# Softmax reciprocals moved ahead of the routing work, and VectorE instead of GpSimd multiplying the probabilities by them

## The chip, the cores and the metric

The kernel runs on one core of a Trainium2 chip. The core has TensorE (matrix products; PE in the profile), VectorE (DVE), ScalarE (ACT), GpSimd (POOL) and SyncE (SP), each with its own instruction stream; they wait for one another on semaphores. The metric is the device time of the whole program in microseconds (us), as the median of several runs.

## What is computed

Thirty-two sequences of 128 tokens of width 256 go through two layers of gated cross attention, each followed by a mixture of experts. Cut to what matters here:

```python
x = x + tanh(g_xattn[0]) * xattn0(layernorm(x), ctx, bias)   # 16 heads of 64
x = x + tanh(g_ffn[0])   * moe0(layernorm(x))                # 64 experts, top 4
x = x + tanh(g_xattn[1]) * xattn1(layernorm(x), ctx)         # scores clipped to +-11
x = x + tanh(g_ffn[1])   * moe1(layernorm(x))                # 8 experts, top 2

# inside both xattn, per sequence and head
scores = q @ k.T * scale            # 128 x 128
attn   = softmax(scores, axis=-1)   # exp(scores) / sum
out    = attn @ v
```

## The kernel before, in words

The program has six phases one after the other: setup, attention of layer 0, experts 0, attention of layer 1, experts 1, combine. The change touches only the function `attention`, which is built twice, once for each layer. Everything is float32; the projections use a split into a high and a low part with three products each.

`attention` handles the 32 sequences in 16 groups `g` of two. A group's softmax work is cut into 8 units `u` of four heads of one sequence (a tile of 128 x 512 scores). One group takes four steps `w` = 0 to 3, and a step starts two units (2w and 2w+1). Each engine has a function `step(g, w, ...)` with its own instructions in a fixed order, written out by hand; nothing reorders them, and an engine waits at an instruction until its semaphores are reached. The first four and the last groups are written out, the ones between run in a loop of two groups. After the last group two more passes of four steps finish what lags behind.

A unit goes through this pipeline:

- TensorE `scores`: q times k into `psS`, two units at a step's start.
- VectorE `read_scores`: adds the bias and takes the extreme per row (layer 0), or clips (layer 1), into the buffer `S` (four deep).
- ScalarE `exponentials`: exp in place; in layer 0 the sums come along with it.
- VectorE `invert`: the sums (layer 1 reduces them here) and the reciprocal `rz` (L876). The unit it handles is one behind.
- GpSimd `normalise`: multiplies `S` by `rz`, 128 x 512 (L489).
- TensorE `turn_probs`: transposes `S` into `psT` (L1086), two units behind; ScalarE `evac_probs` copies it out; TensorE `weigh_values` multiplies by v. After every fourth unit `project_out` (L1123) multiplies by the output weights.

In between, the same streams carry other work. TensorE projects k, v and q of the next group in twelve jobs (two `EARLY` and one `LATE` job per step). It transposes the context of group g+2 in w = 3 into the bank `psM`, from which ScalarE (`evac_ctx`) copies it to `plain`; `project_out` in w = 3 writes into the same bank and waits for that copy.

The routing for the experts runs one or two groups behind. In w = 1 VectorE does `route_choose` (g-2), then `update_x`; in w = 2 `route_moments` (g-1), `route_norm` (g-1, which needs the reciprocal deviation `rrs` that GpSimd makes in `route_rstd`), `route_read` (g-2) and the chain `route_slots` (g-2). `route_read` (L841 in layer 0, L843 in layer 1) takes counts out of `psM`; TensorE's `router_inputs` (g-1, transposes of `a_rxn`) writes the same bank later in w = 2 and waits for it through `s_sel`:

```python
            def router_inputs(g, par):
                pe.wait_ge(s_rxn, at(g, 1, 1))
                pe.wait_ge(s_x, at(g, GT, GT))
                if begun(g, 1):
                    pe.wait_ge(s_sel, at(g, 1, 0))
                transposes(rxn[:, par], s_rtx)
```

GpSimd also issues the indirect transfers: `scatter` of the routed rows (8 per group in layer 0, 4 in layer 1; it waits for `route_slots`), and in layer 1 `gather` of the experts' rows (8 per group), and computes the small reciprocal deviations (`rstd_of`, `context_rstd`, `route_rstd`).

Of the kernel before, what the change touches and what calls it, by code (L numbers as in the profile page):

```python
# [26 lines left out]
P = 128  # L27
# [132 lines left out]
def attention(nc, t, d, layer):  # L160
# [19 lines left out]
    with ExitStack() as stack:  # L180
# [155 lines left out]
        def run(eng, step, before):  # L336
# [16 lines left out]
            for g in (NG, NG + 1):  # L353
                for w in range(WG):
                    step(g, w, g % 2, False, False)

# [69 lines left out]
        def _(pool):  # L426
# [32 lines left out]
            def scatter(g, par, part):  # L459

                if part == 0:
                    pool.wait_ge(s_slot, at(g, 1, 1))
                    if isinstance(g, int) and g == 0 and first:
                        pool.wait_ge(s_zero[0], 16 * 2 * UG)
                    settle(pool)
                for n in range(part * SC, min(part * SC + SC, GT * K)):
                    i, k = n // K, n % K
                    g_.indirect_dma_start(out=buf, out_offset=bass.IndirectOffsetOnAxis(  # L468
                        ap=disp[:, par, i, k:k + 1], axis=0), in_=rxn[:, par, i], in_offset=None,
                        bounds_check=buf.shape[0] - 1, oob_is_err=False).then_inc(s_out[par], 16)  # L470
# [14 lines left out]
            def normalise(g, u):  # L485
                if has(g, u, 1):
                    pool.wait_ge(s_rz, at(g, RZ * UG, RZ * u))
                    s = S[:, (u - 1) % 4]
                    g_.tensor_tensor(s, s, rz[:, (u - 1) % 2, :].unsqueeze(2).broadcast_to([P, HU, P]), ALU.mult  # L489
                                     ).then_inc(s_norm, 1)  # L490

            def step(g, w, par, proj, prep):
                if w == 2 and routed(g, 1):
                    route_rstd(plus(g, -1))
                normalise(g, 2 * w)
                if w == 0 and not first and begun(g, 1) and has_group(g, 2):
                    gather(plus(g, 2), 2)
                    gather(plus(g, 2), 3)
                if w == 1 and not first and prep:
                    context_rstd(plus(g, 2))  # L500
                if w == 2 and routed(g, 2):
                    scatter(plus(g, -2), par, 0)
                if w == 3 and routed(g, 2):
                    scatter(plus(g, -2), par, 1)
                if w == 3 and prep:
                    rstd_of(plus(g, 2), 0)
                normalise(g, 2 * w + 1)
                if w == 3:
                    if not first and prep:
                        rstd_of(plus(g, 2), 1)  # L510
                    if routed(g, 2) and 2 * SC < GT * K:
                        scatter(plus(g, -2), par, 2)
                    if not first and has_group(g, 3):
                        gather(plus(g, 3), 0)
                        gather(plus(g, 3), 1)
# [27 lines left out]
        def _(act):  # L543
# [86 lines left out]
            def step(g, w, par, proj, prep):  # L630
# [3 lines left out]
                exponentials(g, 2 * w)  # L634
                if proj:
# [15 lines left out]
                if prep and w == 3:  # L651
                    evac_ctx(plus(g, 2))
# [21 lines left out]
        def _(ve):  # L674
# [192 lines left out]
            def invert(g, u):  # L867
                if has(g, u, 1):
# [5 lines left out]
                    if has(g, u, 3):  # L874
                        ve.wait_ge(s_norm, at(g, UG, u - 2))
                    v_.reciprocal(rz[:, (u - 1) % 2], z[:, (u - 1) % 2]).then_inc(s_rz, 1)  # L876

# [34 lines left out]
            def step(g, w, par, proj, prep):  # L912
# [8 lines left out]
                read_scores(g, 2 * w + 1)  # L921
                if w == 0:
                    invert(g, 1)
# [3 lines left out]
                if w == 1:  # L927
# [5 lines left out]
                    invert(g, 3)  # L933
# [3 lines left out]
                if w == 2:  # L937
# [6 lines left out]
                    invert(g, 5)  # L944
                    if not first and prep:
# [4 lines left out]
                if w == 3:  # L950
                    if prep:
                        moments(plus(g, 2), 0)
                    invert(g, 7)
                    if prep:
# [3 lines left out]
                        split_in(plus(g, 2), c_hi, c_lo, s_cT)  # L958
# [42 lines left out]
        def _(pe):  # L1001
# [124 lines left out]
            def step(g, w, par, proj, prep):  # L1126
                scores(g, 2 * w, par)
                scores(g, 2 * w + 1, par)
                if proj:
                    for j in EARLY[w]:  # L1130
                        project(plus(g, 1), 1 - par, j)
# [12 lines left out]
                if prep and w == 3:  # L1144
                    transpose_ctx(plus(g, 2))
# [708 lines left out]
```

## Time and profile before

| | us |
|---|---|
| median of 3 runs | 2218.19 (2217.72 to 2220.32) |
| the profiled execution | 2220.22 |
| its span, first to last instruction | 2218.6 |
| attention of layer 0, steady groups | about 60 to 700 of the span |
| attention of layer 1, steady groups | about 1080 to 1700 of the span |

Share of the span in which each engine was busy: PE 85%, weight loads 76%, DVE 54%, ACT 45%, POOL 40%. The shares are means over phases with different limits, so each attention phase has to be read by itself: a row of the timeline gives an instruction's start, its length, the engine, the line, and in brackets how long the engine had stood idle before it and what ended that. The granted clock (PEclk) is a share of full speed, 2.4 GHz; the other level is 1.2 GHz.

### The profile page before, as it was taken

The numbers are of one execution on the slowest core, as the hardware profiler recorded it, in microseconds if no ns is written. First come the engines' busy times: TensorE is split into PE (matmuls) and PEld (weight loads), VectorE is DVE, ScalarE is ACT, GpSimd is POOL, SyncE is SP. The second block draws the span as 40 slices with busy tenths as digits, with TensorE's granted clock in tenths as the row PEclk, the third lists the DMA queues.
The fourth block names the chain that finished last, engine by engine and source line by source line (L and its number), as shares of the span: only waits on it lengthen the run. The fifth ranks groups of instructions, "written<-read, shape, count | busy, mean of one in ns | idle before, by whom it ended". The sixth has DMA issues, their size and how long they took to land. (4 is left out here: it accounts for less than half of the span.)

```text
span 2218.6 us, 44332 instructions
## 1 busy us (share of the span) xinstructions
PE 1888.0 (85%) x14851; PEld 1693.9 (76%) x14851; DVE 1202.6 (54%) x3374; ACT 1006.9 (45%) x2467; POOL 888.7 (40%) x1032
## 2 busy tenths in 40 slices
PE   5999999998998399985899999999998399999930
PEld 5888878887886278874788887887886399999930
DVE  2556665566556323234577677677675354445423
ACT  4766665666565132223545544545553133333300
POOL 0233344334433522214546555655633422222046
PEclk9999999999998699997999999999999599999965
DMA  6665001000100189973101111111100322222134
GB/s 221 237 248 209 25 31 40 24 24 30 39 16 17 35 270 277 282 230 128 44 29 51 47 38 44 52 34 48 53 11 20 138 91 86 86 85 86 44 97 144
DMA packets 131040, 205.97 MB, mean 93 GB/s; under 512 B 15857, under 2 KB 90130, under 8 KB 130897
## 3 DMA queue, kind: packets, MB, share of 16 engines
q1 hardware_dynamic: 103504, 128.36, 16.8%
q0 software_dynamic: 27392, 75.84, 11.8%
q8 instruction: 74, 1.21, 0.2%
q14 instruction: 70, 0.57, 0.1%
HBM read 111.56 MB, written 94.37 MB: 93 GB/s over the span
## 5 line engine op out<-in xcount | busy, mean ns | idle before, releaser
L489 POOL TENSOR_TENSOR a_S<-a_S,a_rz 128x512 f32<-128x512 f32 x256 | 266.8, 1047 | 303.1 <-DVE a_rz L876 301.8
L468 POOL DMA_INDIRECT buf<-a_rxn,a_disp x192 | 197.4, 1028 | 206.3 <-DVE comb L860 87.5
L1123 PE MATMUL a_psM<-a_wo,a_oT 128*128 128x256 f32 x1024 | 237.2, 385 | 29.0 <-ACT a_plain L552 15.6
L1123 PEld LDWEIGHTS a_psM<-a_wo,a_oT 128*128 128x128 f32 x1024 | 193.8, 192 | 62.3 <-issue 14.9
L1086 PE MATMUL a_psT<-ident,a_S 128*128 128x128 f32 x1024 | 154.9, 291 | 63.7 <-POOL a_S L489 63.1
L607 ACT ACTIVATE a_S<-a_S,a_mn 128x128 f32<-128x128 f32 x512 | 198.0, 391 | 21.2 <-DVE a_mn L895 21.2
L79 PE MATMUL e_psH<-e_x_hi,e_w_hi 128*128 128x256 f32 x640 | 185.1, 289 | 0.0
L1086 PEld LDWEIGHTS a_psT<-ident,a_S 128*128 128x128 f32 x1024 | 120.8, 148 | 83.4 <-POOL a_S L489 76.9
L81 PE MATMUL e_psH<-e_x_hi,e_w_lo 128*128 128x256 f32 x640 | 181.8, 284 | 0.0
L80 PE MATMUL e_psH<-e_x_lo,e_w_hi 128*128 128x256 f32 x640 | 181.7, 284 | 0.0
L619 ACT ACTIVATE a_PT<-a_psT 128x512 f32<-128x512 f32 x256 | 141.5, 593 | 56.3 <-PE a_psT L1086 54.8
L79 PE MATMUL a_psP<-a_x_hi,a_wq_hi 128*128 128x256 f32 x512 | 160.7, 314 | 5.2 <-DVE a_x_lo L753 5.2
L79 PE MATMUL a_psP<-a_c_hi,a_wk_hi 128*128 128x256 f32 x512 | 155.7, 304 | 9.0 <-DVE a_c_lo L753 9.0
L628 ACT ACTIVATE a_oT<-a_psV 128x512 f32<-128x512 f32 x128 | 75.6, 591 | 184.7 <-PE a_psV L1099 184.7
L1075 PE MATMUL a_psS<-a_kT,a_qT 64*128 64x128 f32 x2048 | 150.7, 287 | 2.1 <-ACT a_qT L592 1.6
L80 PE MATMUL a_psP<-a_x_lo,a_wq_hi 128*128 128x256 f32 x512 | 150.8, 295 | 0.0
L81 PE MATMUL a_psP<-a_x_hi,a_wq_lo 128*128 128x256 f32 x512 | 150.4, 294 | 0.0
L81 PE MATMUL a_psP<-a_c_hi,a_wk_lo 128*128 128x256 f32 x512 | 146.8, 287 | 0.0
L80 PE MATMUL a_psP<-a_c_lo,a_wk_hi 128*128 128x256 f32 x512 | 146.7, 287 | 0.0
L1099 PE MATMUL a_psV<-a_PT,a_v 128*64 128x128 f32 x2048 | 142.6, 282 | 3.4 <-ACT a_PT L619 3.3
L1075 PEld LDWEIGHTS a_psS<-a_kT,a_qT 64*128 64x128 f32 x2048 | 126.0, 189 | 24.4 <-issue 23.6
L481 POOL DMA_INDIRECT a_rows<-y,a_idx x128 | 127.4, 995 | 36.5 <-issue 35.6
(185 smaller groups left out, 4988.4 us busy)
## 6 DMA issues: line engine op xcount, KB each, us to landing
y<-e_y SPq DMA_DIRECT2D x104, 256.0 KB, 2.8
buf<-a_zeros SPq DMA_DIRECT2D x16, 1280.0 KB, 6.9
buf<-a_zeros SPq DMA_DIRECT2D x16, 1024.0 KB, 5.8
e_w_in<-in_L_ffn_w SPq DMA_DIRECT2D x64, 256.0 KB, 4.1
e_rows<-buf POOLq DMA_DIRECT2D x64, 256.0 KB, 4.6
a_ctx<-in_ctx SPq DMA_DIRECT2D x32, 256.0 KB, 2.7
e_w_out<-in_L_ffn_w SPq DMA_DIRECT2D x64, 128.0 KB, 4.5
e_w<-in_L_ffn_W_in SPq DMA_DIRECT2D x8, 1024.0 KB, 6.2
```

The costliest lines, as they stand in the source:

```text
L79: pe.matmul(dst, a_hi, b_hi, start=start, stop=False)
L80: pe.matmul(dst, a_hi, b_lo, start=False, stop=False)
L81: return pe.matmul(dst, a_lo, b_hi, start=False, stop=stop)
L468: g_.indirect_dma_start(out=buf, out_offset=bass.IndirectOffsetOnAxis(ap=disp[:, par, i, k:k + 1], axis=0), in_=rxn[:, par, i], in_offset= ...
L481: g_.indirect_dma_start(out=rows[:, n, :], out_offset=None, in_=d["y0"], in_offset=bass.IndirectOffsetOnAxis(ap=idx[:, n:n + 1], axis=0)). ...
L489: g_.tensor_tensor(s, s, rz[:, (u - 1) % 2, :].unsqueeze(2).broadcast_to([P, HU, P]), ALU.mult).then_inc(s_norm, 1)
L607: ins = a.activation(s[:, h], s[:, h], ACT.Exp, bias=mn[:, u % 2, h:h + 1], scale=-1.0, accum_out=z[:, u % 2, h:h + 1])
L619: a.activation(PT[:, u % 2], psT[u % 2][:], ACT.Copy).then_inc(s_PT, 1)
L1075: ins = mm(psS[:, odd, u % 2 * 2 + i], qT[rows_, par, pair, cols], kT[rows_, par, pair, cols], start=True, stop=True)
L1086: ins = tp(psT[u % 2][:, h], S[:, (u - 2) % 4, h], t.ident[:])
L1099: ins = mm(psV[odd * DH:(odd + 1) * DH, (un % 2) * 2 + i], v[:, vpar, un // UT, head * DH:(head + 1) * DH], PT[:, u % 2, 2 * odd + i], sta ...
L1123: ins = mm(psM[:, 0], oT[:, c], wo[:, c], start=c == 0, stop=c == HP - 1)
```

## The change

Five things are done, all in `attention`. (1) `normalise` disappears from GpSimd; VectorE's `invert` does the multiply itself, right behind the reciprocal, after a wait for it. (2) The second `invert` of a step moves directly behind the second `read_scores`, ahead of the splitting, the routing and the row additions that stood before it. (3) GpSimd's transfers are spread: in layer 0 the last two scatters of a group move into the next step, w = 0 (which needs one more step at the very end); in layer 1 the gathers of parts 1, 2 and 3 move from w = 3, 0 and 0 to w = 0, 1 and 1. (4) GpSimd's `rstd_of` stands ahead of the scatters in w = 3. (5) TensorE's context transposes in w = 3 stand between the two `EARLY` jobs instead of behind the `LATE` one, and ScalarE's `evac_ctx` accordingly behind the first exponentials.

```diff
@@ GpSimd
-            def normalise(g, u):
-                if has(g, u, 1):
-                    pool.wait_ge(s_rz, at(g, RZ * UG, RZ * u))
-                    s = S[:, (u - 1) % 4]
-                    g_.tensor_tensor(s, s, rz[:, (u - 1) % 2, :].unsqueeze(2).broadcast_to([P, HU, P]), ALU.mult
-                                     ).then_inc(s_norm, 1)
-
             def step(g, w, par, proj, prep):
                 if w == 2 and routed(g, 1):
                     route_rstd(plus(g, -1))
-                normalise(g, 2 * w)
...
                 if w == 3 and prep:
                     rstd_of(plus(g, 2), 0)
-                normalise(g, 2 * w + 1)
...
+                if w == 2 and routed(g, 2):
+                    scatter(plus(g, -2), 0, SC, par)
+                if w == 3 and routed(g, 2):
+                    scatter(plus(g, -2), SC, 2 * SC, par)
+                if w == 0 and first and routed(g, 3):
+                    scatter(plus(g, -3), 2 * SC, GT * K, 1 - par)
+                if not first:
+                    if w == 0 and begun(g, 1) and has_group(g, 2):
+                        gather(plus(g, 2), 1)
+                    if w == 1 and prep:
+                        context_rstd(plus(g, 2))
+                    if w == 1 and begun(g, 1) and has_group(g, 2):
+                        gather(plus(g, 2), 2)
+                        gather(plus(g, 2), 3)
+                    if w == 3 and prep:
                         rstd_of(plus(g, 2), 1)
-                    if routed(g, 2) and 2 * SC < GT * K:
-                        scatter(plus(g, -2), par, 2)
-                    if not first and has_group(g, 3):
+                    if w == 3 and has_group(g, 3):
                         gather(plus(g, 3), 0)
-                        gather(plus(g, 3), 1)
@@ ScalarE step
                 exponentials(g, 2 * w)
+                if prep and w == 3:
+                    evac_ctx(plus(g, 2))
                 if proj:
                     evac_job(plus(g, 1), 1 - par, EARLY[w][1])
@@ VectorE invert
-                    if has(g, u, 3):
-                        ve.wait_ge(s_norm, at(g, UG, u - 2))
                     v_.reciprocal(rz[:, (u - 1) % 2], z[:, (u - 1) % 2]).then_inc(s_rz, 1)
+                    ve.wait_ge(s_rz, at(g, RZ * UG, RZ * u))
+                    v_.tensor_tensor(s, s, rz[:, (u - 1) % 2, :].unsqueeze(2).broadcast_to([P, HU, P]), ALU.mult
+                                     ).then_inc(s_norm, 1)
@@ VectorE step
                 read_scores(g, 2 * w + 1)
+                invert(g, 2 * w + 1)
...
-                    invert(g, 3)
...
-                    invert(g, 5)
...
-                    invert(g, 7)
@@ TensorE step
-                    for j in EARLY[w]:
-                        project(plus(g, 1), 1 - par, j)
+                    project(plus(g, 1), 1 - par, EARLY[w][0])
+                if prep and w == 3:
+                    transpose_ctx(plus(g, 2))
+                if proj:
+                    project(plus(g, 1), 1 - par, EARLY[w][1])
```

Where the instructions stand is seen best in the built programs. VectorE in layer 0, from the start of w = 1 (the `invert` of the step's start is the first row) into `route_choose`; before:

```order
L876 RECIPROCAL a0_rz<-a0_z 128x4
L889 SCALAR_TENSOR_TENSOR a0_S<-side,a0_psS 128x128 x4
L895 TENSOR_REDUCE a0_mn<-a0_S 128x4
L889 SCALAR_TENSOR_TENSOR a0_S<-side,a0_psS 128x128 x4
L895 TENSOR_REDUCE a0_mn<-a0_S 128x4
L753 TENSOR_TENSOR a0_x_lo<-a0_plain,a0_x_hi 128x512
L876 RECIPROCAL a0_rz<-a0_z 128x4
L813 TENSOR_SCALAR a0_rrz<-a0_rrz,gate 128x2
```

The same place after the change:

```order
L867 RECIPROCAL a0_rz<-a0_z 128x4
L869 TENSOR_TENSOR a0_S<-a0_S,a0_rz 128x512
L883 SCALAR_TENSOR_TENSOR a0_S<-side,a0_psS 128x128 x4
L889 TENSOR_REDUCE a0_mn<-a0_S 128x4
L883 SCALAR_TENSOR_TENSOR a0_S<-side,a0_psS 128x128 x4
L889 TENSOR_REDUCE a0_mn<-a0_S 128x4
L867 RECIPROCAL a0_rz<-a0_z 128x4
L869 TENSOR_TENSOR a0_S<-a0_S,a0_rz 128x512
L746 TENSOR_TENSOR a0_x_lo<-a0_plain,a0_x_hi 128x512
L806 TENSOR_SCALAR a0_rrz<-a0_rrz,gate 128x2
```

Two multiplies have come in, and the second reciprocal has moved ahead of the split `a0_x_lo`. VectorE in layer 0, in w = 2, from the step's first `invert` to `route_read` (`a0_sel`) and the first row of `route_slots`; before:

```order
L876 RECIPROCAL a0_rz<-a0_z 128x4
L889 SCALAR_TENSOR_TENSOR a0_S<-side,a0_psS 128x128 x4
L895 TENSOR_REDUCE a0_mn<-a0_S 128x4
L787 TENSOR_SCALAR a0_rxn<-x_all,a0_rmv,a0_rrs 128x256 x2
L889 SCALAR_TENSOR_TENSOR a0_S<-side,a0_psS 128x128 x4
L895 TENSOR_REDUCE a0_mn<-a0_S 128x4
L841 TENSOR_TENSOR a0_sel<-a0_oh,a0_psM 128x256 x2
L850 TENSOR_REDUCE a0_pos<-a0_sel 128x8
```

After:

```order
L867 RECIPROCAL a0_rz<-a0_z 128x4
L869 TENSOR_TENSOR a0_S<-a0_S,a0_rz 128x512
L883 SCALAR_TENSOR_TENSOR a0_S<-side,a0_psS 128x128 x4
L889 TENSOR_REDUCE a0_mn<-a0_S 128x4
L780 TENSOR_SCALAR a0_rxn<-x_all,a0_rmv,a0_rrs 128x256 x2
L883 SCALAR_TENSOR_TENSOR a0_S<-side,a0_psS 128x128 x4
L889 TENSOR_REDUCE a0_mn<-a0_S 128x4
L867 RECIPROCAL a0_rz<-a0_z 128x4
L869 TENSOR_TENSOR a0_S<-a0_S,a0_rz 128x512
L834 TENSOR_TENSOR a0_sel<-a0_oh,a0_psM 128x256 x2
L843 TENSOR_REDUCE a0_pos<-a0_sel 128x8
```

`route_read` now stands behind two multiplies of this step and a reciprocal that used to follow `route_slots`. GpSimd in layer 1, in a group behind the loop, from w = 0 to the scatter of w = 2 (`a1_crs` is the context's reciprocal deviation, `a1_rrs` the routing's); before:

```order
L489 TENSOR_TENSOR a1_S<-a1_S,a1_rz 128x512
L481 DMA a1_rows<-y0,a1_idx 128x256 x4
L489 TENSOR_TENSOR a1_S<-a1_S,a1_rz 128x512 x2
L444 TENSOR_SCALAR a1_cve<-a1_cmv 128x2
L446 TENSOR_TENSOR a1_crs<-a1_cve,minus_half 128x2
L489 TENSOR_TENSOR a1_S<-a1_S,a1_rz 128x512
L453 TENSOR_SCALAR a1_rve<-a1_rmv 128x2
L455 TENSOR_TENSOR a1_rrs<-a1_rve,minus_half 128x2
```

After:

```order
L482 DMA a1_rows<-y0,a1_idx 128x256 x2
L445 TENSOR_SCALAR a1_cve<-a1_cmv 128x2
L447 TENSOR_TENSOR a1_crs<-a1_cve,minus_half 128x2
L482 DMA a1_rows<-y0,a1_idx 128x256 x4
L454 TENSOR_SCALAR a1_rve<-a1_rmv 128x2
L456 TENSOR_TENSOR a1_rrs<-a1_rve,minus_half 128x2
L469 DMA buf1<-a1_rxn,a1_disp 20480x256 x2
```

The multiplies are gone, and four gathers now stand between the context's deviation and the routing's.

## Rows read from the trace of the kernel before

**Rows 1.** Windows: start:end, length, busy us (instructions) of each engine, PEclk, DMA share, GB/s.

```profile
412.70:429.50 16.80, 13.51 (x100) 11.70 (x98) 7.26 (x26) 8.80 (x32) 12.39 (x13) 0.90 0.21 72
1300.20:1343.00 42.80, 39.77 (x341) 34.91 (x339) 30.99 (x92) 21.31 (x40) 24.61 (x29) 1.00 0.15 43
```

**Rows 2.** Timeline of PE, w = 2 and 3 of one group, layer 0; 1326.98 layer 1.

```profile
408.81 1.07 PE L1086 MATMUL a_psT<-ident,a_S 128*128 128x128 f32 x8
...
411.15 0.60 PE L1007 MATMUL a_psM<-ident,a_rxn 128*128 128x128 f32 x4
...
419.31 0.82 PE L1086 MATMUL a_psT<-ident,a_S 128*128 128x128 f32 x4 [2.38 <-POOL a_S L489]
...
423.47 0.60 PE L1007 MATMUL a_psM<-ident,a_ctx 128*128 128x128 f32 x4
...
1326.98 0.60 PE L1007 MATMUL a_psM<-ident,a_rxn 128*128 128x128 f32 x4
```

**Rows 3.** Timeline of PE: project_out of w = 3, first and last steady group, each layer.

```profile
114.52 3.69 PE L1123 MATMUL a_psM<-a_wo,a_oT 128*128 128x256 f32 x16 [0.83 <-ACT a_plain L549]
...
646.70 3.69 PE L1123 MATMUL a_psM<-a_wo,a_oT 128*128 128x256 f32 x16 [0.83 <-ACT a_plain L549]
...
1127.24 3.69 PE L1123 MATMUL a_psM<-a_wo,a_oT 128*128 128x256 f32 x16 [1.25 <-ACT a_plain L552]
...
1634.38 3.69 PE L1123 MATMUL a_psM<-a_wo,a_oT 128*128 128x256 f32 x16 [1.25 <-ACT a_plain L552]
```

**Rows 4.** Timeline of PE, first group of layer 1, w = 1.

```profile
1066.23 2.11 PE L1086 MATMUL a_psT<-ident,a_S 128*128 128x128 f32 x8 [3.41 <-POOL a_S L489]
```

**Rows 5.** All of L753's `a_x_lo` in layer 0: ns min/median/max.

```profile
L753 DVE TENSOR_TENSOR a_x_lo<-a_plain,a_x_hi x14: 679/681/682, 93.3 to 665.6; 128x512 fp32r<-128x512 f32 x14
```

**Rows 6.** Timeline of DVE in layer 0: w = 1 (440 on), and w = 1 and 2 one group earlier.

```profile
400.37 0.68 DVE L815 TENSOR_TENSOR prob<-a_top,a_rrz 128x8 f32 x1 [0.27 <-DVE a_idf L814]
...
407.52 1.15 DVE L787 TENSOR_SCALAR a_rxn<-x_all,a_rmv,a_rrs 128x256 f32 x2
...
410.10 0.74 DVE L841 TENSOR_TENSOR a_sel<-a_oh,a_psM 128x256 f32<-128x256 f32 x2
...
411.72 0.17 DVE L853 TENSOR_SCALAR a_over<-a_pos 128x8 f32<-128x8 f32 x1 [0.16 <-DVE a_pos L850]
...
440.46 0.18 DVE L876 RECIPROCAL a_rz<-a_z 128x4 f32<-128x4 f32 x1 [1.33 <-ACT a_S L607]
440.55 0.88 DVE L889 SCALAR_TENSOR_TENSOR a_S<-side,a_psS 128x128 f32<-128x128 f32 x4
```

**Rows 7.** Timeline of ACT in layer 0, exponentials of w = 1: first and last instruction.

```profile
442.19 0.40 ACT L607 ACTIVATE a_S<-a_S,a_mn 128x128 f32<-128x128 f32 x1 [0.47 <-DVE a_mn L895]
...
443.65 0.19 ACT L607 ACTIVATION_READ_ACCUMULATOR a_S<-a_S,a_mn 128x1 f32 x1
```

**Rows 8.** Timeline of DVE in layer 1, w = 1 and 2 of one group.

```profile
1311.18 0.69 DVE L872 TENSOR_REDUCE a_z<-a_S 128x4 f32<-128x512 f32 x1 [1.09 <-ACT a_S L612]
...
1312.01 1.29 DVE L897 TENSOR_SCALAR a_S<-a_psS 128x512 f32<-128x512 f32 x2
...
1323.04 1.34 DVE L787 TENSOR_SCALAR a_rxn<-x_all,a_rmv,a_rrs 128x256 f32 x2
...
1324.89 0.24 DVE L843 TENSOR_TENSOR a_sel<-a_oh,a_psM 128x16 f32<-128x16 f32 x2
```

**Rows 9.** Timeline of POOL in layer 1: two of four gathers in w = 0, and w = 1.

```profile
1306.26 0.99 POOL L481 DMA_INDIRECT a_rows<-y,a_idx  x1 [0.16 <-issue]
...
1310.06 0.95 POOL L481 DMA_INDIRECT a_rows<-y,a_idx  x1 [0.30 <-issue]
...
1316.33 0.72 POOL L446 TENSOR_TENSOR a_crs<-a_cve,minus_half 128x2 f32<-128x2 f32 x1
```

**Rows 10.** Timeline, start of layer 1: DVE's row additions and a gather of POOL.

```profile
1042.19 0.95 POOL L481 DMA_INDIRECT a_rows<-y,a_idx  x1 [0.31 <-issue]
...
1042.45 1.67 DVE L694 SCALAR_TENSOR_TENSOR x_all<-a_rows,prob,x_all 128x256 f32<-128x256 f32 x4 [2.65 <-DMA a_rows<-y,a_idx]
```

More of the change, by code:

```diff
@@ L355, in run @@
                     step(g, w, g % 2, False, False)
+            step(NG + 2, 0, NG % 2, False, False)
         def x_tile(g, i):
@@ L457, in _, with scatter @@
             SC = 3 if first else 2
-            def scatter(g, par, part):
-                if part == 0:
+            def scatter(g, begin, end, par):
+                if begin == 0:
                     pool.wait_ge(s_slot, at(g, 1, 1))
@@ L465, in scatter @@
                     settle(pool)
-                for n in range(part * SC, min(part * SC + SC, GT * K)):
+                for n in range(begin, end):
                     i, k = n // K, n % K
@@ L494, in step @@
                     route_rstd(plus(g, -1))
-                normalise(g, 2 * w)
[L496 to L504, printed above, removed]
                 if w == 3 and prep:
                     rstd_of(plus(g, 2), 0)
-                normalise(g, 2 * w + 1)
-                if w == 3:
-                    if not first and prep:
+                if w == 2 and routed(g, 2):
[13 more added lines that the diff above has]
+                    if w == 3 and prep:
                         rstd_of(plus(g, 2), 1)
-                    if routed(g, 2) and 2 * SC < GT * K:
-                        scatter(plus(g, -2), par, 2)
-                    if not first and has_group(g, 3):
+                    if w == 3 and has_group(g, 3):
                         gather(plus(g, 3), 0)
-                        gather(plus(g, 3), 1)
             def before():
@@ L650, in step @@
                     evac_x(plus(g, 1))
-                if prep and w == 3:
-                    evac_ctx(plus(g, 2))
                 exponentials(g, 2 * w + 1)
@@ L921, in step @@
                 read_scores(g, 2 * w + 1)
+                invert(g, 2 * w + 1)
                 if w == 0:
-                    invert(g, 1)
                     if routed(g, 2):
@@ L943, in step @@
                         context_norm(plus(g, 2))
-                    invert(g, 5)
-                    if not first and prep:
                         add_rows(plus(g, 2), 2)
@@ L952, in step @@
                         moments(plus(g, 2), 0)
-                    invert(g, 7)
-                    if prep:
+                        split_in(plus(g, 2), c_hi, c_lo, s_cT)
                         if not first:
@@ L957, in step @@
                             moments(plus(g, 2), 1)
-                        split_in(plus(g, 2), c_hi, c_lo, s_cT)
                     update_x(g, w)
@@ L1143, in step @@
                     transpose_x(plus(g, 1))
-                if prep and w == 3:
-                    transpose_ctx(plus(g, 2))
                 project_out(g, w, proj, prep)
```

## The prediction

> **What bounds the kernel now.** TensorE is the busiest engine, so I first cut the span into windows and asked where it stands still in the two attention phases. In layer 0 the stretch of w = 3 and the output projection has 13.51 us of TensorE work in 16.80 us, at a granted clock of 0.90; in layer 1 a whole group has 39.77 us in 42.80 us, at 1.00 [rows 1]. The timeline then names the waits. In layer 0 TensorE waits 2.38 us in w = 3 for GpSimd's multiply (`a_S`, L489). Afterwards it runs at the lower level, 1.2 GHz, for a while: the same transposes and q job that take 411.15 - 408.81 = 2.34 us in w = 2 take 423.47 - 419.31 = 4.16 us here, 1.82 us more, with a short second wait in it [rows 2]. Then `project_out` waits another 0.8 us for the copy `plain` [rows 3]. The window agrees: 0.10 short of full speed over 16.8 us is 3.4 us at half speed, that is 1.7 us of work lost [rows 1]. One group takes (646.70 - 114.52) / 12 = 44.35 us in layer 0 and (1634.38 - 1127.24) / 12 = 42.26 us in layer 1 [rows 3]. Without the three items layer 0 would need 44.35 - 2.38 - 1.82 - 0.8 = 39.35 us. Layer 1 has the same projections and products, so I take this floor there as well; its waits are thus worth 2.9 us a group, 1.25 of them for `plain` [rows 3], and its clock stays up through them [rows 1].
>
> **What the change removes.** GpSimd's multiply stood behind the scatters and their wait for `route_slots`; on VectorE it does not, so the wait in w = 3 goes, with its fall of the clock. The context transposes come one projection job, eight transposes and another job earlier, so `plain` is ready. That would be 5.0 us in each of 13 routed groups of layer 0 and 2.9 us in 12 of layer 1. But VectorE's stream gets longer, and something TensorE needs hangs on it.
>
> **The price of one multiply.** VectorE has no multiply of this shape yet. The nearest row is its 128 x 512 subtraction of two SBUF tensors, 0.68 us [rows 5]; bounds are 0.34 us (half, were it faster) and 1.0 us (one and a half). I take 0.68, it is the same shape and kind. An `invert` used to cost 0.09 us of VectorE's stream (440.46 to 440.55); now the reciprocal (0.18) must end, the wait for an engine's own result follows (0.16 at 411.72), and the multiply, of which the next instruction overlaps about 0.08 [rows 6]. That is 0.18 + 0.16 + 0.60 = 0.94 us, or 0.85 us more than before.
>
> **What is late next, layer 0.** `route_read` ended at 410.10 + 0.74 = 410.84 [rows 6], and TensorE began `router_inputs`, which waits for it, at 411.15 [rows 2]: 0.31 us of room. I follow VectorE from the first `invert` of w = 1, which starts when ScalarE is done (440.46, after 1.33 us of idling [rows 6]) and so doesn't move:
> first invert, +0.85. The second one now stands ahead of the split and must wait for this step's exponentials; those were released by VectorE's row minimum (0.47 us idle at 442.19) and ended at 443.84 [rows 7], so they end at 444.69. VectorE would be there about 0.28 us earlier; with its multiply that makes +1.98. In `route_choose` the product for 8 numbers took 0.68 us, because GpSimd's multiply ran at that moment [rows 6]; with that gone I put it at 0.17 us, so +1.47. First invert of w = 2: +2.32. `route_norm` took 1.15 us for two pieces [rows 6], again beside GpSimd's multiply; unhindered 0.73, so +1.90. The invert that now stands ahead of `route_read` counts whole, 0.94: +2.84. Less the room, TensorE waits 2.84 - 0.31 = 2.5 us for `route_read`, in every routed group. Bounds of this wait: with the multiply at 0.34 us it is 4 x 0.34 shorter, 1.2 us; at 1.0 us it is 3.8 us. It is as long as the one that goes (2.38), so I let the clock fall after it too: 1.7 us. Layer 0 gains 5.0 - 2.5 - 1.7 = 0.8 us a group, 13 times: **-10 us**.
>
> **Layer 1.** The same walk, with one more turn. VectorE reaches the context's moments +0.85 (first invert), +0.2 (exponentials) and + a whole second invert of 0.83 + 0.85 (0.83 is 1311.18 to 1312.01 [rows 8]): +2.73. GpSimd computes the context's deviation behind that; it ended at 1317.05, so now at 1319.78. Then come the four gathers that were moved here. Four took 1306.26 to 1311.01, 4.75 us [rows 9]; they end at 1324.7. Only then follows `route_rstd`, a pair of small operations, about 1.0 us with 0.15 to start: 1325.85. `route_norm` needs it and started at 1323.04 [rows 8]: +2.8, though VectorE itself would have been ready about 1 us earlier. It no longer meets GpSimd's multiply (1.34 us against 0.7): +2.15. The moved invert adds 1.68: +3.83. `route_read` ends at 1325.13 + 3.83 = 1328.96 [rows 8], and TensorE wants to go on at 1326.98 [rows 2]: **2.0 us of wait**. VectorE stays late through w = 3 and w = 0: it gives back one old invert (0.9 us) and finds TensorE 2.0 us later. I find 0.3 us of wait at the probabilities' transposes, 0.4 at `plain` and about 0.7 at the next x transposes, where the clock may stay full; if it falls, VectorE catches up meanwhile. I take 1.1 us for all of this, between 0 and 2. A group: 39.35 + 2.0 + 1.1 = 42.45 us against 42.26, 12 times: **+2 us**.
>
> **The rest.** The two first groups of each layer have no `route_read` and lose only the waits for `plain`, 2 x 0.83 and 2 x 1.25 [rows 3]: -4 us. In layer 1's first group the multiply sat behind GpSimd's gathers, 3.41 us of wait, and the transposes after it ran at half speed (2.11 us for eight against 1.07 [rows 2, 4]): -3.4 and -1.7. The spread scatters of layer 0 are free: behind them GpSimd has nothing but small deviations that no engine needs in that step. The extra step at the end issues only two scatters that stood in the step before. In the last groups TensorE waits on chains of both kinds; I put them at 0, between -5 and +5.
>
> **Sum.** -10 + 2 - 4 - 5 = -17 us. The profiled execution took 2220.22 us (span 2218.6), 2 us above the median of 2218.19; I take the 17 us off the median: **2201 us**. From no change a measurement of this kernel can tell about 0.2%, 4.4 us.
>
> **Does GpSimd hold the new multiply?** The row says no: four row additions with two SBUF inputs each took 1.67 us, 0.42 apiece, while a gather was being issued for 0.95 us [rows 10]. The Trainium skill (SBUF - State Buffer, section Who interferes with whom) says that a VectorE instruction with two SBUF inputs contends with a GpSimd instruction that reads SBUF, and that one of the two then blocks for the whole instruction. If issuing an indirect transfer counted as such reading, the sum would be that of the rival "held"; by the row it stays 2201.
>
> **The rivals.**
> *The wait is shorter and the clock stays up.* The waits of 1.25 us in layer 1 leave it at 1.00 [rows 1, 3], those of 2.38 do not [rows 2]. My 2.5 us is near; a few tenths in each of four inverts decide. Then layer 0 gains 13 x 1.7 = 22 us more: 2179 us (2155 to 2190).
> *`route_read` is on time after all.* Then all waits go: 13 x 5.0 + 12 x 2.9 + 4 + 5 = 109 us, 2109 us. Against it: only 0.31 us of room.
> *Held.* In layer 1 two multiplies fall beside the moved gathers. Held 0.95 us each [rows 10], 12 groups: 11 us if the first hides behind the late `route_rstd`, else 23 us: 2212 to 2224 us, about no change.
> *VectorE becomes the bound in layer 1 (slower).* It is busy 30.99 us of 42.80 [rows 1]. Eight inverts add 8 x 0.85 = 6.8 us, the lost collisions give back about 2: 35.8 us, 84% of 42.45 us. That leaves 6.6 us for all its waits; now it idles 11.8 us. The change loses on the whole once more than 6.6 + 17/12 = 8.0 us of that cannot be squeezed out. At 9.4 us the group takes 45.2 us, 33 us more in 12 groups: 2234 us. For it speaks that its instructions are short and many wait for the one before; against it, that much of the idling is waiting for TensorE and ScalarE. The Trainium skill (Perfetto Trace Analysis, section Identifying the Most-Contended Engine) ranks the engines by occupancy, TensorE by its weight loads; those were busy 34.91 us of 42.80 [rows 1], 82% of 42.45 us, so by that ranking VectorE would become layer 1's most contended engine, and the slower rival the likelier. It gives no time of its own.
>
> **How the numbers follow.** Forecast (2190 to 2213) 0.42; clock stays up 0.18; all waits gone 0.05; held, or gains and losses cancel, 0.13; VectorE bound 0.22. The first three are faster by over 0.2% (below 2213.8): 0.65; the fourth is within 0.2%, the fifth slower. The range 2160 to 2234 leaves out the third, a sliver of the second and the far half of the last, under 0.2.
>
> **What the new profile would show.** Right: no wait of TensorE for `a_S` in w = 3 of layer 0, a new one of about 2.5 us at `router_inputs` for `a_sel` in w = 2, clock of a layer-0 group still 0.96; VectorE's multiply at 0.68 us; in layer 1 `route_norm` waiting for `a_rrs` behind four gathers; periods near 43.6 and 42.5 us. Wrong: `router_inputs` without a wait, or under 1.7 us with the clock at 1.00; multiplies well over 0.68 us; or VectorE without gaps in layer 1 and a period over 44 us.

## The result, and the profile after

The changed kernel takes 2168.24 us (median of 4 runs, 2166.75 to 2168.93) against 2219.26 us of the kernel before beside it: ratio 0.977 (95% interval 0.975 to 0.979), 51 us faster. The forecast was 17 us. The profiled executions differ by nearly as much (spans of 2166.0 and 2218.6 us, 52.6 apart), so the traces can say where the gain lies.

First the windows: of the kernel after, the twelve steady groups of layer 0 and of layer 1, the first group of layer 1, and the end of layer 0 (columns as in [rows 1]):

```profile
114.58:606.66 492.08, 470.75 (x4047) 418.92 (x4046) 372.82 (x1213) 337.80 (x1129) 122.13 (x139) 1.00 0.21 74
1072.05:1583.77 511.72, 478.73 (x4045) 420.48 (x4045) 395.75 (x1176) 255.93 (x481) 197.58 (x238) 1.00 0.14 43
990.83:1033.97 43.14, 37.45 (x300) 33.69 (x301) 29.02 (x68) 20.55 (x38) 18.41 (x22) 0.90 0.19 56
606.66:733.80 127.14, 79.97 (x646) 67.84 (x645) 76.58 (x259) 53.17 (x189) 44.60 (x49) 0.81 0.11 35
```

The same four stretches of the kernel before:

```profile
114.52:646.70 532.18, 493.40 (x4044) 434.93 (x4045) 323.29 (x1116) 339.33 (x1129) 218.51 (x238) 0.96 0.19 69
1127.24:1634.38 507.14, 476.58 (x4044) 418.67 (x4045) 364.02 (x1074) 256.68 (x481) 290.66 (x336) 1.00 0.15 44
1036.24:1087.79 51.55, 41.41 (x301) 36.65 (x301) 28.66 (x71) 22.81 (x41) 26.47 (x32) 0.82 0.15 42
646.70:779.71 133.01, 84.28 (x645) 71.27 (x645) 67.81 (x239) 52.38 (x186) 58.46 (x63) 0.78 0.09 30
```

Layer 0's steady groups give 40.1 us (41.01 us a group instead of 44.35), layer 1's first group 8.4, layer 0's end 5.9; layer 1's steady groups cost 4.6 (42.64 us a group instead of 42.26). The clock of layer 0's steady groups, which was to stay at 0.96, is 1.00, and TensorE's busy time is 22.7 us less for the same products (493.40 - 470.75).

TensorE's timeline after, layer 0, from `router_inputs` of one group to that of the next (L996 `a_rxn`; L1112 is `project_out`):

```profile
393.31 0.63 PE L996 MATMUL a_psM<-ident,a_rxn 128*128 128x128 f32 x4 [1.89 <-DVE a_sel L834]
399.38 1.04 PE L1075 MATMUL a_psT<-ident,a_S 128*128 128x128 f32 x8
401.68 3.62 PE L1112 MATMUL a_psM<-a_wo,a_oT 128*128 128x256 f32 x16
434.21 0.63 PE L996 MATMUL a_psM<-ident,a_rxn 128*128 128x128 f32 x4 [1.68 <-DVE a_sel L834]
```

The waits of w = 3 [rows 2, 3] are gone, and the new one stands where it was forecast, at `router_inputs`, for `a_sel`. But it is 1.67 to 1.89 us long in all 13 groups, not 2.5, and the products behind it run at full speed. VectorE's timeline shows how it comes about, here the first reciprocal of w = 1 and the inverts of w = 2:

```profile
376.13 0.18 DVE L867 RECIPROCAL a_rz<-a_z 128x4 f32<-128x4 f32 x1 [1.32 <-ACT a_S L600]
...
387.16 0.15 DVE L867 RECIPROCAL a_rz<-a_z 128x4 f32<-128x4 f32 x1
387.34 0.69 DVE L869 TENSOR_TENSOR a_S<-a_S,a_rz 128x512 f32<-128x512 f32 x1
387.95 0.87 DVE L883 SCALAR_TENSOR_TENSOR a_S<-side,a_psS 128x128 f32<-128x128 f32 x4
389.46 0.73 DVE L780 TENSOR_SCALAR a_rxn<-x_all,a_rmv,a_rrs 128x256 f32 x2
391.61 0.17 DVE L867 RECIPROCAL a_rz<-a_z 128x4 f32<-128x4 f32 x1
391.81 0.69 DVE L869 TENSOR_TENSOR a_S<-a_S,a_rz 128x512 f32<-128x512 f32 x1
392.42 0.74 DVE L834 TENSOR_TENSOR a_sel<-a_oh,a_psM 128x256 f32<-128x256 f32 x2
```

The multiply takes 0.69 us, as taken. It starts 0.18 to 0.20 us after the reciprocal's start here (0.17 to 0.22 over all 256), hardly later than the reciprocal's end: a whole invert is 387.95 - 387.16 = 0.79 us of the stream (0.79 to 0.82 in the four), 0.70 more than before, not 0.85. Before, VectorE's same walk began here:

```profile
396.02 0.18 DVE L876 RECIPROCAL a_rz<-a_z 128x4 f32<-128x4 f32 x1 [1.32 <-ACT a_S L607]
```

From the first reciprocal of w = 1 to the end of `route_read` VectorE now needs 393.16 - 376.13 = 17.03 us instead of 410.84 - 396.02 = 14.82 [rows 6]: 2.21 us more where 2.84 were forecast. Less the room of 0.31 that is the wait of 1.9 us.

In layer 1 the forecast chain is there. GpSimd (context's deviation, the last gather, routing's deviation), then VectorE:

```profile
1221.75 0.72 POOL L447 TENSOR_TENSOR a_crs<-a_cve,minus_half 128x2 f32<-128x2 f32 x1
...
1226.55 0.95 POOL L482 DMA_INDIRECT a_rows<-y,a_idx  x1 [0.30 <-issue]
1227.53 0.23 POOL L454 TENSOR_SCALAR a_rve<-a_rmv 128x2 f32<-128x2 f32 x1
1227.85 0.72 POOL L456 TENSOR_TENSOR a_rrs<-a_rve,minus_half 128x2 f32<-128x2 f32 x1
```

```profile
1228.61 0.74 DVE L780 TENSOR_SCALAR a_rxn<-x_all,a_rmv,a_rrs 128x256 f32 x2 [1.34 <-POOL a_rrs L456]
```

VectorE waits 1.34 us for a deviation that stands behind four gathers, and TensorE 1.4 to 2.3 us at `router_inputs` and 0.5 to 1.3 us at later places. After the longest of these waits, 2.29 us, the clock fell once in layer 1 too (0.96 over that group).

### The profile page after: what moved, and what is told of

It is laid out like the page before. It is cut to its first block and busy times, and to the rows that moved or that the text cites. A ratio compares the mean times of both kernels' runs of the same rounds, so it can differ in the third digit from the quotient of the medians.

```text
span 2166.0 us, 44028 instructions
## 1 busy us (share of the span) xinstructions
PE 1858.5 (86%) x14851; PEld 1673.9 (77%) x14851; DVE 1315.6 (61%) x3630; ACT 1002.8 (46%) x2467; POOL 637.1 (29%) x776
## 5 line engine op out<-in xcount | busy, mean ns | idle before, releaser
L1112 PE MATMUL a_psM<-a_wo,a_oT 128*128 128x256 f32 x1024 | 232.7, 380 | 2.5 <-ACT a_oT L621 1.4
L1112 PEld LDWEIGHTS a_psM<-a_wo,a_oT 128*128 128x128 f32 x1024 | 191.6, 190 | 31.0 <-ACT a_plain L545 2.0
L869 DVE TENSOR_TENSOR a_S<-a_S,a_rz 128x512 f32<-128x512 f32 x256 | 177.3, 693 | 8.8
L1075 PE MATMUL a_psT<-ident,a_S 128*128 128x128 f32 x1024 | 137.6, 275 | 9.2 <-DVE a_S L869 9.2
L482 POOL DMA_INDIRECT a_rows<-y,a_idx x128 | 132.1, 1032 | 36.5 <-issue 33.4
L1088 PEld LDWEIGHTS a_psV<-a_PT,a_v 128*64 128x64 f32 x2048 | 110.9, 138 | 38.1 <-issue 30.3
L1628 DVE TENSOR_TENSOR e_h<-e_h,e_psH 128x512 f32<-128x512 f32 x80 | 51.4, 684 | 142.3 <-PE e_psH L81 142.3
```

The source lines that it names most:

```text
L482: g_.indirect_dma_start(out=rows[:, n, :], out_offset=None, in_=d["y0"], in_offset=bass.IndirectOffsetOnAxis(ap=idx[:, n:n + 1], axis=0)). ...
L869: v_.tensor_tensor(s, s, rz[:, (u - 1) % 2, :].unsqueeze(2).broadcast_to([P, HU, P]), ALU.mult).then_inc(s_norm, 1)
L1075: ins = tp(psT[u % 2][:, h], S[:, (u - 2) % 4, h], t.ident[:])
L1088: ins = mm(psV[odd * DH:(odd + 1) * DH, (un % 2) * 2 + i], v[:, vpar, un // UT, head * DH:(head + 1) * DH], PT[:, u % 2, 2 * odd + i], sta ...
L1112: ins = mm(psM[:, 0], oT[:, c], wo[:, c], start=c == 0, stop=c == HP - 1)
```

## The experiments

Times are medians beside the kernel before on the same chip; ratios to it have their 95% interval. Against the changed kernel's 0.977, 0.1% is 2.2 us. A period is the time from one `router_inputs` to the next.

**Was it VectorE, or the order?** The multiply goes back to GpSimd, everything else stays.

```diff
@@ VectorE invert
-                    v_.tensor_tensor(s, s, rz..., ALU.mult).then_inc(s_norm, 1)
@@ GpSimd step
                     route_rstd(plus(g, -1))
+                normalise(g, 2 * w)
+                normalise(g, 2 * w + 1)
```

> The changed kernel with the multiply back on GpSimd, two multiplies at the start of each step ahead of all transfers; everything else stays changed. Theory 'order': the gain came from putting reciprocal and multiply ahead of the scatters, not from VectorE. GpSimd's multiply (1.04 us) is then ready long before TensorE asks, VectorE gets back about 0.6 us in each invert, the wait of 1.8 us at router_inputs in layer 0 shrinks to under 0.5 us (13 x 1.5 = 20 us), and layer 1 loses about 1 us of its 3.2 us of waits a group (12 us): about 2136 us, between 2118 and 2152. Rival 'engine': on GpSimd the multiply is late again whatever its place, the wait for a_S in w = 3 of layer 0 comes back at 2 us with its fall of the clock: 2195 to 2215 us.

Measured 2172.67 us, ratio 0.979 (0.977 to 0.980): no difference from the change, between the two theories. GpSimd's timeline in layer 0 and TensorE's wait say why:

```profile
400.42 1.09 POOL L469 DMA_INDIRECT buf<-a_rxn,a_disp  x1 [3.19 <-DVE comb L862]
...
404.08 2.06 POOL L490 TENSOR_TENSOR a_S<-a_S,a_rz 128x512 f32<-128x512 f32 x2
```

```profile
405.20 0.66 PE L1083 MATMUL a_psT<-ident,a_S 128*128 128x128 f32 x4 [1.64 <-POOL a_S L490]
```

I had put the multiplies ahead of their own step's scatters, but those of w = 3 still stood behind the scatters of w = 2, which wait for the slots. The wait at `router_inputs` is 0 to 0.4 us, as 'order' says; one of 1.5 to 1.9 us in w = 3 (4.28 in the first group) has taken its place. In the next version no waiting scatter stands ahead of a multiply:

```diff
@@ GpSimd step, on top of the above
-                if w == 2 and routed(g, 2):
-                    scatter(plus(g, -2), 0, SC, par)
                 if w == 3 and routed(g, 2):
-                    scatter(plus(g, -2), SC, 2 * SC, par)
+                    scatter(plus(g, -2), 0, 4, par)
                 if w == 0 and first and routed(g, 3):
-                    scatter(plus(g, -3), 2 * SC, GT * K, 1 - par)
+                    scatter(plus(g, -3), 4, GT * K, 1 - par)
```

with `gather` 2 also ahead of `context_rstd`.

> As the first run with the multiply on GpSimd, but no transfer that waits for route_slots stands ahead of a multiply that TensorE soon needs: the scatters begin in w = 3 behind both multiplies (4) and end in w = 0 (4), and in layer 1 only two gathers stand between the context's and the routing's deviation. Theory 'order': the waits of 1.6 us for a_S in w = 3 of layer 0 (13 groups, 21 us) and about half of the 2 us a group in layer 1 (12 us) go: about 2140 us, between 2130 and 2150, better than the changed kernel and than the one with an early route_read. Rival 'engine': GpSimd as second link of the chain leaves as much waiting as VectorE did: 2160 to 2172 us.

Measured 2150.89 us, 0.968 (0.966 to 0.970). Layer 0's groups take 39.39 us, all but free of waits, and it is faster than the change without VectorE. Layer 1 falls short of the forecast of 2140 us: its start waits 4.89 us for a multiply behind the first gathers, and its groups about 1.5 us for others (3.13 us in one, with a fall of the clock).

**Is the new wait only the lateness of `route_read`?**

```diff
@@ VectorE step
                 read_scores(g, 2 * w + 1)
+                if w == 2 and routed(g, 2):
+                    route_read(plus(g, -2))
                 invert(g, 2 * w + 1)
```

(and out of its place behind that.)

> The changed kernel with route_read moved ahead of the second invert in w = 2, both layers. Theory 'route_read': TensorE's new wait at router_inputs is nothing but the lateness of route_read. The invert ahead of it takes 0.8 us in layer 0, so the wait falls from 1.8 to 1.0 us there (13 x 0.8 = 10 us); in layer 1 it takes 1.5 us, the wait nearly goes, but part of it returns at later waits for VectorE (8 to 12 us of 18 kept): about 2149 us, between 2142 and 2158. Rival 'VectorE bound': VectorE's whole stream sets the pace, TensorE waits later for what it no longer waits for here: 2165 to 2170 us.

Measured 2151.38 us, 0.969 (0.968 to 0.971). Layer 0: wait 0.87 to 1.09 us, period 40.21 us, as forecast. Layer 1: the wait mostly goes, but waits of 0.2 to 0.7 us at the context's transposes and the probabilities take its place, and its period hardly moves. So 'route_read' holds in layer 0, the rival in layer 1.

**When does the clock fall?** Extra products ahead of `route_read`, in layer 0 alone, are to lengthen that one wait; their results are read by nobody.

```diff
@@ VectorE route_read (n = 1, 2, 5)
+                for i in range(n if first else 0):
+                    v_.tensor_tensor(junk[:, i], oh[:, i % GT], psM[:, i % GT, 0:E]..., ALU.mult)
```

> The changed kernel with one extra VectorE product of 128 x 256 (about 0.37 us, into a tile nobody reads) ahead of route_read, layer 0 only. The wait at router_inputs grows from 1.8 to about 2.15 us. Theory 'length': the clock falls after it, as before the change it fell after waits of 2.1 us: 13 x (0.37 + 1.7) = 27 us, 2195 us. Rival 'place': TensorE's clock stays at 1.00 after a wait at this place in the step: 13 x 0.37 = 5 us, 2173 us.

> The same with two extra products (0.74 us): the wait grows to about 2.5 us, the length that was forecast. Theory 'length': the clock falls in every group: 13 x (0.74 + 1.7) = 32 us, 2200 us. Rival 'place': the clock stays at 1.00: 13 x 0.74 = 10 us, 2178 us.

> The changed kernel with five extra products ahead of route_read in layer 0 (one cost 0.34 us in the earlier runs): the wait at router_inputs is about 3.4 us. Theory 'length after all': from some length on the clock falls after every such wait, as before the change it fell in every group: 13 x (1.7 + 1.7) = 44 us over the changed kernel, 2212 us. Rival 'place': it falls in some groups only, as with two products (5 of 12): 13 x 1.7 + 5 x 1.7 = 31 us, 2199 us.

Measured 2181.70 us, 0.983 (0.981 to 0.984); 2191.16 us, 0.987 (0.985 to 0.988); 2219.20 us, 0.999 (0.998 to 1.000). For one and two products both theories are wrong, the truth lies between; with five the time is above both. Two groups with two products, TensorE's waits and the windows behind them:

```profile
273.70 0.63 PE L999 MATMUL a_psM<-ident,a_rxn 128*128 128x128 f32 x4 [2.36 <-DVE a_sel L837]
317.02 0.63 PE L999 MATMUL a_psM<-ident,a_rxn 128*128 128x128 f32 x4 [2.54 <-DVE a_sel L837]
```

```profile
273.70:317.02 43.32, 40.78 (x337) 36.22 (x338) 32.00 (x104) 28.08 (x94) 11.06 (x12) 0.96 0.09 31
317.02:358.62 41.60, 39.24 (x338) 34.95 (x338) 31.80 (x104) 28.14 (x94) 10.58 (x12) 1.00 0.09 32
```

After 2.36 us the clock fell (0.96 over the group, 1.5 us more TensorE time), after 2.54 us it did not. By the granted clock of each group it fell after 0 of 12 waits in the change (1.7 to 1.9 us; after 1 of 12 in a later run whose layer 0 has the same waits), 3 of 12 with one product (2.0 to 2.6), 5 of 12 with two (2.3 to 2.6) and 10 of 12 with five (3.3 to 3.8). Each count is that of the one profiled execution; the times of the kernel with two products spread over 6.4 us, as much as four falls cost. The length of a wait alone does not decide: with one product the clock fell after waits of 2.03, 2.04 and 2.14 us and after none of the four of 2.33 to 2.56. Two groups of that run:

```profile
231.90 0.63 PE L999 MATMUL a_psM<-ident,a_rxn 128*128 128x128 f32 x4 [2.56 <-DVE a_sel L837]
355.98 0.63 PE L999 MATMUL a_psM<-ident,a_rxn 128*128 128x128 f32 x4 [2.03 <-DVE a_sel L837]
```

```profile
231.90:273.17 41.27, 39.24 (x337) 34.92 (x338) 31.45 (x103) 28.17 (x94) 10.57 (x12) 1.00 0.10 33
355.98:399.09 43.11, 40.75 (x337) 36.17 (x338) 31.46 (x103) 28.04 (x94) 10.74 (x12) 0.96 0.09 30
```

What does decide between such groups stays open. With five products VectorE is so late that TensorE also waits 1.6 to 1.8 us at the next x transposes in three groups; one of them is long for that reason, with the clock up:

```profile
484.44 0.63 PE L999 MATMUL a_psM<-ident,a_xn 128*128 128x128 f32 x4 [1.81 <-DVE a_pr L789]
```

```profile
462.24:507.15 44.91, 39.41 (x337) 34.92 (x338) 32.65 (x107) 28.13 (x94) 10.67 (x12) 1.00 0.08 30
```

The kernel before fell in 12 of 12 with 2.1 to 2.5 us. There a second wait of up to 0.3 us and the one for `plain` follow, but they come too late to bring the clock down in their own group. In the group of [rows 2] it is down from 419.66 on, while those two waits end at 420.30 and 424.81; windows, then the two waits:

```profile
419.31:419.66 0.35, 0.35 (x3) 0.35 (x4) 0.18 (x1) 0.00 (x0) 0.35 (x1) 1.00 0.00 0
419.66:423.07 3.41, 3.24 (x16) 2.85 (x15) 0.00 (x0) 1.19 (x2) 2.64 (x4) 0.50 0.11 38
423.07:424.81 1.74, 1.00 (x9) 0.77 (x8) 0.00 (x0) 1.11 (x3) 1.65 (x3) 1.00 0.38 135
```

```profile
420.30 1.11 PE L1086 MATMUL a_psT<-ident,a_S 128*128 128x128 f32 x4 [0.17 <-POOL a_S L489]
424.81 3.72 PE L1123 MATMUL a_psM<-a_wo,a_oT 128*128 128x256 f32 x16 [0.74 <-ACT a_plain L549]
```

Whether the wait for `plain` of the group before has a part in it, the next two runs were to tell.

**Part (5) alone, and all but part (5).** First the kernel before with the context's transposes and copy moved as in the change, then the changed kernel with them back:

```diff
@@ TensorE step (and ScalarE's evac_ctx with it)
-                    for j in EARLY[w]:
-                        project(plus(g, 1), 1 - par, j)
+                    project(plus(g, 1), 1 - par, EARLY[w][0])
+                if prep and w == 3:
+                    transpose_ctx(plus(g, 2))
+                if proj:
+                    project(plus(g, 1), 1 - par, EARLY[w][1])
```

> The kernel before with part (5) of the change alone: context transposes and their copy earlier. Theory 'removed waits': the waits for plain at project_out (0.8 us in 14 groups of layer 0, 1.2 us in 13 of layer 1, 26 us in all) go and nothing takes their place: 2219 - 26 = 2193 us, between 2188 and 2199. Rival 'passed on': in both layers TensorE only reaches the next wait for GpSimd's multiply earlier and waits there for what it saved: 2212 to 2219 us.

> The changed kernel with part (5) undone: context transposes behind the last job of w = 3 and their copy late again. Theory 'a second wait brings the clock down': layer 0 then has a wait of 1.8 us in w = 2 and one of 0.8 us for plain in w = 3, and the clock falls in a good part of the 13 groups: 13 x 0.8 + some 6 x 1.7 + 12 x 1.2 in layer 1 = 35 us over the changed kernel, about 2203 us. Rival 'waits only': they are too far apart, 25 us over it: 2193 us. If TensorE, late through its other waits, finds plain ready: 2168 to 2175 us.

The first: 2197.25 us, 0.989 (0.988 to 0.991), near 'removed waits' in sum, but by another way, so by luck. Layer 0's period falls by 2.07 us, not 0.8: half of it is TensorE time, because the clock now falls in 5 of 12 groups only, the rest waits, since the one for the multiply is shorter too (1.7 to 2.1 us). Two groups, without and with a fall:

```profile
274.08:315.59 41.51, 39.48 (x339) 34.91 (x338) 27.15 (x94) 28.25 (x94) 18.52 (x20) 1.00 0.10 32
315.59:358.91 43.32, 41.01 (x340) 36.38 (x338) 27.23 (x94) 28.24 (x94) 18.50 (x20) 0.96 0.08 30
```

Layer 1's grows by 0.9 us. TensorE waits at other places for the multiply, mostly 1.0 and 1.9 us in a group, so the waits are passed on there, as the rival says. The growth is the clock's: it falls in 8 of 12 groups of layer 1, where before it fell in none. Two of them, without and with a fall:

```profile
1305.37:1347.69 42.32, 39.46 (x340) 34.85 (x338) 30.77 (x91) 21.40 (x40) 24.20 (x28) 1.00 0.14 44
1347.69:1391.70 44.01, 41.01 (x340) 36.41 (x339) 30.65 (x91) 21.17 (x40) 24.18 (x28) 0.96 0.13 42
```

The second: 2205.80 us, 0.993 (0.991 to 0.996), 36 us over the change, near the 2203 us of 'a second wait'. VectorE's split of the copied context, which the change also moved forward in w = 3, stays there. Layer 0's period is 42.55 us, 1.5 more, with waits for `plain` of 0.7 to 1.05 us and the clock falling in 3 of 12 groups, not 6, after the same waits at `router_inputs` that leave it up in the change. In all three the fall comes ahead of the wait for `plain` of its own group; here that wait ends at 415.72:

```profile
404.87:405.80 0.93, 0.93 (x10) 0.76 (x12) 0.75 (x2) 0.27 (x1) 0.00 (x0) 1.00 0.00 0
405.80:409.21 3.41, 3.41 (x31) 2.85 (x28) 1.85 (x9) 2.35 (x10) 0.82 (x1) 0.50 0.00 0
```

```profile
404.87 0.63 PE L996 MATMUL a_psM<-ident,a_rxn 128*128 128x128 f32 x4 [1.89 <-DVE a_sel L834]
415.72 3.72 PE L1112 MATMUL a_psM<-a_wo,a_oT 128*128 128x256 f32 x16 [0.74 <-ACT a_plain L542]
```

So the theory's sum agrees and its parts do not: the wait for `plain` does not bring the clock down in its own group. That the one of the group before does, some 30 us earlier, is not shown: 3 falls in 12 are few, beside the 1 in 12 of a run without it, and in the first run the wait in front had changed too.

**What did spreading the transfers do?**

```diff
@@ GpSimd step, layer 1, first run
-                    if w == 1 and prep:
-                        context_rstd(plus(g, 2))
                     if w == 1 and begun(g, 1) and has_group(g, 2):
                         gather(plus(g, 2), 2)
                         gather(plus(g, 2), 3)
+                    if w == 1 and prep:
+                        context_rstd(plus(g, 2))
@@ GpSimd step, second run: scatters and gathers where they were before
+                if w == 0 and not first and begun(g, 1) and has_group(g, 2):
+                    gather(plus(g, 2), 2)
+                    gather(plus(g, 2), 3)
```

> The changed kernel with the four gathers of w = 1 in layer 1 put ahead of the context's deviation, where GpSimd stands idle for over 10 us, instead of behind it. Theory 'late a_rrs': VectorE's wait of 0.8 to 1.3 us for a_rrs in w = 2 goes, route_read is about 1 us earlier, TensorE's wait at router_inputs in layer 1 falls from 1.6 to about 0.6 us, and a third of the gain returns at later waits: 12 groups x 0.7 = 8 us under the changed kernel's 2168, about 2160 us. Rival 'VectorE bound': the wait for a_rrs is only one of the gaps and VectorE is late through its own work: within 3 us of the changed kernel.

> The changed kernel with part (3) undone: GpSimd's scatters and gathers at their old places (scatters in w = 2 and 3, gathers of parts 2 and 3 in w = 0, of part 1 in w = 3). Theory 'spreading cost layer 1': with VectorE doing the multiplies no engine that TensorE waits for stands behind a transfer, except the routing's deviation behind the gathers that the change put into w = 1. Without them layer 1 wins what the run with the gathers first won, 17 us, and layer 0 nothing: about 2151 us. Rival 'spreading helped': some deviation or row addition of w = 3 or w = 0 is late behind the bunched transfers and gives it back: 2162 to 2172 us.

The second run also puts `rstd_of` back behind the scatters of w = 3, so it undoes part (4) as well. Measured 2150.50 us, 0.969 (0.967 to 0.971), twice the gain expected over the change, and 2145.99 us, 0.966 (0.964 to 0.969). Who waited for `a_rrs`, in the changed kernel and in the first of the two (us, times):

```profile
  DVE a_rxn L780: 20.3, 15
```

```profile
  DVE a_rxn L780: 2.6, 2
```

Layer 1's period falls from 42.53 (by this measure) to 41.25 and 40.97 us; layer 0's stays at 41.0 (41.15 in the second, with one fall of the clock). Parts (3) and (4) thus bought nothing in either layer that these runs show, and (3) cost about 20 us in layer 1.

**Together.** First both edits, then `route_read` also ahead of the second `read_scores`:

```diff
                     route_norm(plus(g, -1), 1 - par)
+                if w == 2 and routed(g, 2):
+                    route_read(plus(g, -2))
                 read_scores(g, 2 * w + 1)
```

> The changed kernel with route_read ahead of the second invert of w = 2 and the gathers ahead of the context's deviation, both together. If the two causes are separate, their gains add (17 us for the early route_read as measured, 8 us for the gathers): about 2143 us. If layer 1's remaining waits come from VectorE's own length, the gathers add nothing on top: about 2151 us.

> As the run with early route_read and gathers first (2133 us), but route_read also ahead of the second read_scores of w = 2. Layer 0's remaining wait of 1.0 us at router_inputs goes, since route_read is 1.5 us earlier: 13 us, about 2120 us. If the scores, read 0.75 us later, make the probabilities late in w = 3, half of it is given back: about 2127 us.

Measured 2133.34 us, 0.962 (0.960 to 0.964): the gains as measured add (17 and 18 us). Then 2129.36 us, 0.959 (0.956 to 0.961), the fastest version, 91 us under the kernel before. Its layer 0 has no wait for `a_sel` left in the steady groups, but 0.2 to 0.5 us for ScalarE's copies of the probabilities and the context instead, and a period of 39.81 us; the step from the version ahead of it is within the intervals, not the 13 us, nor clearly the 6, that were expected.

## Why the prediction was wrong

The direction, the place of the new wait and layer 1's chain were right; the size was not. The step that failed reads: TensorE waits "2.84 - 0.31 = 2.5 us for `route_read`", and "It is as long as the one that goes (2.38), so I let the clock fall after it too: 1.7 us."

- **The wait's size.** 1.8 us instead of 2.5, which is 12 x 0.7 = 8 us. Four inverts were priced at 0.94 us of the stream and took 0.79 to 0.82. I had taken the 0.16 us that other chained rows show [rows 6] for the wait on the reciprocal; behind the multiply's wait the trace shows some 0.03. This explains 0.5 to 0.6 of the 0.63 us.
- **The clock.** In layer 0's steady groups it never fell: 12 x 1.7 = 20 us. That it would was inferred from the length of one wait, 2.38 us. At the length that I forecast it fell in 5 of 12 groups, so the inference would have been too dear by more than half even with the right wait. Why the kernel before fell in every group after waits of 2.1 to 2.5 us stays open: the waits that followed there end after the fall has begun, and like waits in the runs with extra products brought it in some groups only.
- **Layer 1's steady groups.** +2 us forecast, +4.6 measured, with the waits named (a late `a_rrs` behind the gathers, 2.0 us forecast and 1.7 measured on the mean at `router_inputs`, 1.1 forecast and 1.0 measured later). The waits were thus a little shorter than forecast; what is over is TensorE's own time, 478.73 / 12 = 39.9 us a group, where layer 0's floor of 39.35 had been put. What I didn't draw from my own step is its price: the gathers' place costs 17 to 22 us, as the two runs without it show.
- **Starts and ends.** Layer 1's first group gave 8.4 us where 3.4 + 1.7 + 1.25 = 6.3 stood; its TensorE time fell by 4.0 us, not 1.7, since more than the eight transposes had run at the lower level. Layer 0's end gave 5.9 us, where 0.8 for the last routed group and 0 for the rest stood: between its last two `router_inputs` a wait of 3.2 us for GpSimd's multiply went, and 2.8 us of TensorE time. Layer 0's first groups gave nothing instead of 1.7.
- **The waits removed.** The 5.0 us a group of layer 0 were right: 44.35 - 41.01 + 1.8 = 5.1.
- **The rivals.** "The wait is shorter and the clock stays up" is what happened in layer 0 (2179 us, 2155 to 2190, against 2168.24 measured). I had seen that a few tenths in each invert decide, and gave it 0.18. But its rule, which goes by the length of the wait alone, is no more borne out than the forecast's. "Held" did not happen: over 256 multiplies the mean is 693 ns, over the 92 of them that overlap the issue of an indirect transfer 694, and the longest, three that began 0.03 to 0.04 us ahead of a gather's start, took 0.76 us. On the question put there to the Trainium skill (SBUF - State Buffer, section Who interferes with whom), the issue of an indirect transfer did not block the multiply. "VectorE becomes the bound" did not happen in sum: it was busy 395.75 of 511.72 us, 77%, below the weight loads' 82%. Its lateness does set layer 1's remaining waits, as the early `route_read` showed there.

## What to carry to other kernels

A wait put in place of another of like length is not worth zero: whether TensorE's clock falls after it has to be priced as a range, from no group to every group, since like waits did both here. When a chain of engines is reordered, look for the instruction that waits with work queued behind it: here scatters ahead of multiplies and gathers ahead of a deviation were worth about 20 us each, while the first swap of the engine back to GpSimd cost 4 us, within the intervals. The multiply on GpSimd in a better order beat the changed kernel, and the one on VectorE in better orders (2151 to 2129 us) was as fast or faster. An edit's worth depends on what else waits: the same move of the context's transposes, made in the kernel before, gained in one layer and lost in the other.

## What the runs showed of the hardware

VectorE's multiply by a reciprocal that it has just computed starts 0.17 to 0.22 us after that reciprocal's start, some 0.03 after its end, while other chained rows idle 0.15 us and more for their own results; the shorter one was not expected. Small VectorE operations get faster once GpSimd multiplies no more: the product for 8 numbers 0.17 us instead of 0.68, the two pieces of `route_norm` 0.73 instead of 1.15 [rows 6]. GpSimd's multiplies of the kernel before, and the product after:

```profile
399.99 1.04 POOL L489 TENSOR_TENSOR a_S<-a_S,a_rz 128x512 f32<-128x512 f32 x1 [2.67 <-DVE a_rz L876]
407.16 1.03 POOL L489 TENSOR_TENSOR a_S<-a_S,a_rz 128x512 f32<-128x512 f32 x1
```

```profile
382.25 0.17 DVE L808 TENSOR_TENSOR prob<-a_top,a_rrz 128x8 f32 x1 [0.27 <-DVE a_idf L807]
```

The slow product ended at 401.05, 0.02 us after GpSimd's multiply beside it (401.03). In the first run with the multiply back on GpSimd, where it falls elsewhere, that product took 0.17 us and the row ahead of it, `a_rrz`, 1.00 instead of 0.20, again ending 0.02 us after the multiply. And TensorE's clock after waits of 1.7 to 2.6 us falls in some groups of a regular loop and not in others; a fall costs 1.5 us of TensorE time.
